# Cross-attention and linear-attention block on eight cores: order of the key projection, engine of the key softmax differences, place of the key reciprocal

## The chip, the cores and the metric

The kernel runs on all 8 cores of one Trainium2 chip, four cores to a die. A time is the device time of the slowest core, in microseconds (us). The cores exchange nothing: each computes 33 of a batch's 128 tokens (the first of them is the neighbour that the token mixing wants, and is dropped), with its own copy of the weights.

## The reference, cut to what matters

```
x = x + cross_attention(layernorm(x), ctx, ctx)     # 16 heads of 32, 2048 context rows
# second stage, per token l; H=16 heads, d,e in 32
c  = layernorm(x)
Q, K, V = c @ W_Q.T, c @ W_K.T, c @ W_V.T           # each [l, 16, 32]
sK = softmax(K over heads)                          # for each d
G  = einsum('lhd,lhe->lde', sK, V)
x  = x + einsum('lhd,lde->lhe', softmax(Q over d), G)
x  = x + gated_channel_mix(layernorm(x))            # token shift, squared relu, sigmoid gate
```

The second stage has no attention between tokens: for each token it multiplies three 16 x 32 matrices. The change lies in it.

## The kernel before, in words

Activations lie with features on the 128 partitions (512 features in KT = 4 tiles) and TQ = 33 tokens along the row. There is no planner: each engine has its own list of instructions, written out by hand and run in that order, and counts in semaphores tie the lists together. An engine that waits holds up everything behind it in its list.

The first 128 us are the cross-attention. Its output projection (L485) writes the residual in two halves; VectorE makes from each half the centred activations `cen` (L1048) and splits them in three bfloat16 parts, `cen_parts` (L811, L812). The variance is added later, as a factor on the projected keys and queries, so projections start from centred, unscaled data.

Second stage, TensorE's list: the value projection's first output tile (L551, instructions at L308), by halves of the input; the key projection in bfloat16 parts (L555, instructions at L320), 48 matmuls that wait for both halves; the variance (L302); the query projection, 48 matmuls (L320); the four maxima of the keys spread over partitions (L564); two more tiles of the value projection (L566); three matmuls of no use to the result, `stay_busy` (L294); the key softmax's sums, `ksum_mm` (L570); the last value tile (L572); four `stay_busy`; the head sums of the queries, `heads_mm` (L576); the transposes of the values (L585); four `stay_busy`; sK x Q per token (L593); and then the products with V (L604, L608), the mean (L612, L613), seven `stay_busy` and the channel mix (L620 on).

VectorE's list: sums of the parts (L1059, L1070), maxima, the key differences (L1078, L1083), the query differences (L1080), the query sums and factors (L1086 to L1092), the reciprocal of the key sums `r_k` (L1094), the transposed queries `eq` (L1096, which signals `q_over`), four copies of `eq` times `r_k` into `q_t`, one for each 32 partitions (L1106), and the head column `q_heads` of `q_t` (L1103, L1109).

ScalarE's list: standard deviation (L646), exponentials of the queries (L761, two), exponential of the keys (L763), four copies of the keys into `k_t` (L767), four copies of the values into `v_t` (L771), the rows `v_rows` (L774, L776). The copies move 32 partitions each to partitions 0 to 31, since the per-token products have heads in the row. The transposes at L585 wait for all four `v_t` copies. GpSimd has finished its list before the second stage begins.

Of the kernel before, what the change touches and what calls it, by code (L numbers as in the profile page):

```python
# [27 lines left out]
KT = D // P  # L28
# [16 lines left out]
TP = 96  # L45
# [14 lines left out]
PARTS = 3  # L60
# [5 lines left out]
def perceiver(nc, x, cols, consts, bv, wq, wkt, ctx_t, ctx_r, wv, wo, w_q, w_k, w_v, f_k, f_r, f_v, out):  # L66
    with ExitStack() as ctx:
# [63 lines left out]
        w_sb = {n: place(n + "_sb", [P, KT, D]) for n in TAIL_WEIGHTS}  # L131
        w_parts = {n: place(n + "_parts", [P, PARTS, KT, D], BF16) for n in ("w_q", "w_k")}
# [23 lines left out]
        k_t = place("k_t", [P, TQ, HPT, KT])  # L156
        q_t = place("q_t", [P, TQ, H + 1])
# [9 lines left out]
        mixed = place("mixed", [P, 2, KT, TQ])  # L167

        cen_parts = place("cen_parts", [P, PARTS, KT, TP])
        q_heads = place("q_heads", [P, TQ])  # L170
        v_sum = place("v_sum", [P, NG + 1])
        v_mask = place("v_mask", [P, NG, TG])
        share = place("share", [P, TQ])
# [3 lines left out]
        cen = cen_parts[:, 0, :, :]  # L177
# [10 lines left out]
        k_sum = place("k_sum", [P, KT, TQ])  # L188
        sq = place("sq", [P, KT, TQ])
        std = place("std", [P, 4, TQ])  # L190
        q_tr = place("q_tr", [P, KT, TB])
        q_mx = place("q_mx", [P, KT, TB // HD])
        q_over = place("q_over", [P, KT, TB // HD])
        eq = place("eq", [P, KT, TB])
        rstd_row = place("rstd_row", [P, TB])
        rstd_col = place("rstd_col", [P, TB])
        ek = place("ek", [P, KT, TQ])
        km = place("km", [P, 2, TP])
# [12 lines left out]
            "c_set ct_hi_set ct_lo_set cr_hi_set cr_lo_set qk_mm s_set top_set tr_mm dg_set bc_mm sub_set p_set "  # L211
            "p_hi_set p_lo_set acc_set acc_scaled pv_mm pv_last sum_mm u_act u_dve o_mm a_set bv_added y_mm y_mean_mm "
            "res_half wo_sum wo_mean x1_set cen_split mix_split relu_split proj_q proj_k proj_v km_set spread_mm "
            "ek_sub ek_exp eq_sub eq_exp ksum_mm k_rows q_over q_rows v_rows_t vt_mm v_copied g_mm g_set "
            "g_last_set q_heads heads_mm share_set h_mean h_added h_mm o_last_set x2_set r_mixed mix_k k_mm r_mm "
            "gate_set f_mm fin_set zero_set stored").split()}
        in_ct = [sem(f"in_ct{i}") for i in range(len(CT_LOADS))]
# [9 lines left out]
        def over(a, n):  # L227

            return a.unsqueeze(2).to_broadcast([a.shape[0], a.shape[1], n])

        def tiles_over(a, n):

            return a.unsqueeze(1).to_broadcast([a.shape[0], n, a.shape[1]])
# [50 lines left out]
        def _(pe):  # L284
# [19 lines left out]
            def project(bank, w, src, outs=range(KT), ins=range(KT)):  # L304

                for m in outs:
                    for kt in ins:
                        last = pe.matmul(ps[:, bank, m * TP:(m + 1) * TP], w[:, kt, m * P:m * P + P], src[:, kt, :],  # L308
                                         start=kt == 0, stop=kt == KT - 1)
                return last  # L310

            def project_parts(bank, name, x, outs=range(KT)):


                w = w_parts[name]
                for m in outs:
                    for part in range(PARTS):
                        o = ps[:, bank, (m * PARTS + part) * TQ:(m + 1) * PARTS * TQ]
                        for kt in range(KT):
                            last = pe.matmul(o, w[:, part, kt, m * P:m * P + P], upper(x[:, 0:PARTS - part, kt, 0:TQ]),  # L320
                                             start=part == 0 and kt == 0, stop=part == PARTS - 1 and kt == KT - 1)
                return last

            def channel_values_first():
# [219 lines left out]
            output_half(1)  # L544


            pe.wait_ge(in_w["w_v"], 16)
            pe.wait_ge(S["pad_set"], 1)
            for h in range(2):
                pe.wait_ge(S["cen_set"], 2 + h)  # L550
                project(4, w_sb["w_v"], cen, range(1), range(h * KT // 2, (h + 1) * KT // 2))  # L551
            pe.wait_ge(part_set["w_k"], 4)
            pe.wait_ge(rest_set["w_k"], 2 * KT)
            pe.wait_ge(S["cen_split"], 2)
            project_parts(3, "w_k", cen_parts).then_inc(S["proj_k"], 1)  # L555
            variances(1, 1)
            pe.wait_ge(part_set["w_q"], 4)
            pe.wait_ge(rest_set["w_q"], 4)
# [4 lines left out]
            for j in range(HPT):  # L563
                last = pe.matmul(ps[:, 5, j * TP:(j + 1) * TP], const[:, C_SPREAD + j, :], km[:, 0, :], start=True, stop=True)  # L564
            last.then_inc(S["spread_mm"], 1)
            project(4, w_sb["w_v"], cen, range(1, 3))  # L566
            stay_busy(3, 6)

            pe.wait_ge(S["ek_exp"], 1)
# [16 lines left out]
            last.then_inc(S["vt_mm"], 1)  # L586
            stay_busy(4, 0)

            pe.wait_ge(S["k_rows"], HPT)
            pe.wait_ge(S["q_rows"], HPT)  # L590
            pe.wait_ge(S["q_heads"], 1)
            for g in range(NG):
                last = pe.matmul(ps[:, 2 + g // 2, g % 2 * GW:(g % 2 + 1) * GW], k_flat[:, g * P:(g + 1) * P],  # L593
# [39 lines left out]
        def _(act):  # L633
# [121 lines left out]
            deviation(1)  # L755
            load_table(ACT.Exp)

            act.wait_ge(S["eq_sub"], 1)
            for b in range(TB // HD):
                o = q_tr[:, :, b * HD:(b + 1) * HD]  # L760
                act.activation(o, o, ACT.Exp, scale=rstd_col[:, b * HD:b * HD + 1]).then_inc(S["eq_exp"], 1)  # L761
            act.wait_ge(S["ek_sub"], 1)
            act.activation(ek[:, :, :], ek[:, :, :], ACT.Exp).then_inc(S["ek_exp"], 1)  # L763

            act.wait_ge(S["ek_exp"], 1)
            for j in range(HPT):
                act.activation(k_t[0:HD, :, j, :], ek[HD * j:HD * (j + 1), :, :].rearrange("p m t -> p t m"),  # L767
                               ACT.Copy).then_inc(S["k_rows"], 1)
            act.wait_ge(S["proj_v"], 1)
            for j in range(HPT):  # L770
                act.activation(v_t[0:HD, :, j, :], ps[HD * j:HD * (j + 1), 4, 0:KT * TP].rearrange("p (m t) -> p t m", m=KT)[:, 0:TQ, :],  # L771
# [20 lines left out]
        def _(dve):  # L792
            chain = [0]

            def mark(ins):

                chain[0] += 1
                ins.then_inc(S["dve_chain"], 1)
                return chain[0]

            def link(ins):

                dve.wait_ge(S["dve_chain"], mark(ins))
# [22 lines left out]
            def over_tiles(bank):  # L826
                return ps[:, bank, 0:KT * TQ].rearrange("p (m t) -> p t m", m=KT)
# [224 lines left out]
            for h, o in enumerate(halves):  # L1052
# [10 lines left out]
            dve.tensor_reduce(km[:, 0, 0:TQ], k_sum[:, :, :].rearrange("p m t -> p t m"), AX_X, ALU.max).then_inc(S["km_set"], 1)  # L1063
            dve.wait_ge(S["std_set"], 2)
            link(dve.reciprocal(rstd_row[:, 0:TQ], std[:, 2, :]))
            link(dve.transpose(rstd_col[:, :], rstd_row[:, :]))

            q_rows = q_tr[:, :, :].rearrange("p m (b d) -> p (m b) d", d=HD)
            dve.wait_ge(S["proj_q"], 1)
            link(dve.tensor_reduce(q_sum[:, :, 0:TQ], sum_of_parts(2), AX_X, ALU.add))  # L1070
            q_turned = mark(dve.transpose(q_tr[:, :, :], q_sum[:, :, :]))
            dve.wait_ge(S["spread_mm"], 1)
            k_top = mark(dve.tensor_reduce(km[:, 1, 0:TQ], ps[:, 5, 0:HPT * TP].rearrange("p (j t) -> p t j", j=HPT)[:, 0:TQ, :],
                                           AX_X, ALU.max))
            dve.wait_ge(S["dve_chain"], q_turned)
            q_top = mark(dve.tensor_reduce(q_mx[:, :, :].rearrange("p m b -> p (m b)"), q_rows, AX_X, ALU.max))
            dve.wait_ge(S["dve_chain"], k_top)
            k_less = mark(dve.tensor_tensor(ek[:, :, :], k_sum[:, :, :], tiles_over(km[:, 1, 0:TQ], KT), ALU.subtract))  # L1078
            dve.wait_ge(S["dve_chain"], q_top)
            dve.tensor_tensor(q_rows, q_rows, over(q_mx[:, :, :].rearrange("p m b -> p (m b)"), HD),  # L1080
                              ALU.subtract).then_inc(S["eq_sub"], 1)
            dve.wait_ge(S["dve_chain"], k_less)
            dve.tensor_tensor(ek[:, :, :], ek[:, :, :], tiles_over(rstd_row[:, 0:TQ], KT), ALU.mult).then_inc(S["ek_sub"], 1)  # L1083

            dve.wait_ge(S["eq_exp"], TB // HD)
            link(dve.tensor_reduce(q_mx[:, :, :].rearrange("p m b -> p (m b)"), q_rows, AX_X, ALU.add))  # L1086
            link(dve.reciprocal(q_over[:, :, :], q_mx[:, :, :]))
            q_scale = mark(dve.tensor_tensor(q_over[:, :, :], q_over[:, :, :], tiles_over(rstd_col[:, 0:TB:HD], KT), ALU.mult))
            dve.wait_ge(S["ksum_mm"], 1)
            k_sums = mark(dve.tensor_reduce(km[:, 1, 0:TQ], over_tiles(7), AX_X, ALU.add))  # L1090
            dve.wait_ge(S["dve_chain"], q_scale)
            q_scaled = mark(dve.tensor_tensor(q_rows, q_rows, over(q_over[:, :, :].rearrange("p m b -> p (m b)"), HD), ALU.mult))  # L1092
            dve.wait_ge(S["dve_chain"], k_sums)
            r_k_set = mark(dve.reciprocal(r_k[:, :], km[:, 1, 0:TQ]))  # L1094
            dve.wait_ge(S["dve_chain"], q_scaled)
            dve.transpose(eq[:, :, :], q_tr[:, :, :]).then_inc(S["q_over"], 1)  # L1096
            dve.wait_ge(S["dve_chain"], r_k_set)
            dve.wait_ge(S["q_over"], 1)

            for j in range(HPT):  # L1100
                if j == HPT - 1:
                    dve.wait_ge(S["heads_mm"], 1)
                    heads_set = mark(dve.tensor_reduce(q_heads[0:HD, :], ps[0:HD, 6, 0:KT * TQ].rearrange("p (m t) -> p t m", m=KT),  # L1103
                                                       AX_X, ALU.add))
                o = slice(HD * j, HD * (j + 1))
                dve.tensor_tensor(q_t[0:HD, :, j * KT:(j + 1) * KT], eq[o, :, 0:TQ].rearrange("p m t -> p t m"), over(r_k[o, :], KT),  # L1106
                                  ALU.mult).then_inc(S["q_rows"], 1)
            dve.wait_ge(S["dve_chain"], heads_set)
            dve.tensor_tensor(q_t[0:HD, :, H], q_heads[0:HD, :], r_k[0:HD, :], ALU.mult).then_inc(S["q_heads"], 1)  # L1109

            dve.wait_ge(S["v_copied"], 1)
            v_sums = mark(dve.tensor_reduce(v_sum[:, 0:NG], v_rows[:, 0:NG, 0, :], AX_X, ALU.add))
# [110 lines left out]
        def _(pool):  # L1223
# [47 lines left out]
                pool.memset(parts[:, i, :, 0, TQ + 2:TQ + 3], 0.0)  # L1271
            pool.memset(cen[:, :, TQ:TP], 0.0).then_inc(S["pad_set"], 1)


# [53 lines left out]
```

## Time and profile before

| what | value |
|---|---|
| times of the runs | 162.3, 162.67, 163.75 us, median 162.67 |
| profiled execution, own time | 162.81 us |
| its slowest core, span | 161.0 us (core 5), 1.81 us of the time lie outside the span |
| spans of the eight cores | 156.6 to 161.0 us |
| busy shares of core 5 | TensorE 93%, VectorE 75%, ScalarE 51%, GpSimd 18% |

A span runs from a core's first to its last instruction. Times in rows are microseconds from the core's own start, so the same step lies at another moment on another core: the second stage starts with L1048 at 127.6 us on core 4 and at 131.6 us on core 6. Everything below is read on core 5 unless a core is named. A row of several instructions of one engine shows the first start and the busy time of all of them; instructions of one engine overlap a little.

### The profile page before, as it was taken

To read this page: it belongs to the slowest core of one execution; us is meant where nothing else is said; L and a number is where in the kernel's file an instruction comes from. 1 tells how busy PE (TensorE), PEld (TensorE's weight loads), DVE (VectorE), ACT (ScalarE), POOL (GpSimd) and SP (SyncE) were. 2 spreads that over 40 slices of the span, in tenths; PEclk is the share of its full clock that TensorE was granted. 3 is DMA by queue.
4 is the path that set the end of the run, shared out by engine and by line. 5 is a ranking of instruction groups with operands and counts; after the bars stand their busy time and mean duration, and the time that the engine had idled before them with its cause. 6 is when DMAs were issued, how large, how long until landed. Compare 5 with 4: busy or idle time off the path is not lost.

```text
span 161.0 us, 3111 instructions; the slowest of 8 cores (156.6 to 161.0 us)
## 1 busy us (share of the span) xinstructions
PE 149.2 (93%) x1281; PEld 143.3 (89%) x1281; DVE 120.4 (75%) x220; ACT 81.3 (51%) x138; POOL 29.3 (18%) x41
## 2 busy tenths in 40 slices
PE   7399999998999999999999999999884899989992
PEld 7299999998998999999999999999874799856892
DVE  0335956679699999793999889999895355877484
ACT  3405474676686488712855832850936104555310
POOL 3040000000000000020000094019999600000000
PEclk9957999999999999999999999999998799997799
DMA  4999999991000000049998001507150000000000
GB/s 52 273 248 421 326 313 352 350 342 69 2 2 4 0 0 0 4 155 287 305 297 326 2 4 24 236 0 265 16 244 0 0 2 4 4 0 0 0 4 17
DMA packets 4189, 19.93 MB, mean 124 GB/s; under 512 B 848, under 2 KB 976, under 8 KB 2256
## 3 DMA queue, kind: packets, MB, share of 16 engines
q1 hardware_dynamic: 4176, 19.74, 37.7%
q8 instruction: 10, 0.16, 0.4%
q14 instruction: 3, 0.02, 0.1%
HBM read 19.68 MB, written 0.07 MB: 123 GB/s over the span
## 4 chain that ended last, share of the span: by engine, by line
PE 63%; DVE 23%; ACT 5%; DMA 4%; issue 3%; SPq 0%; DVEq 0%; ACTq 0%
PE ps L372 9%; PE ps L376 8%; PE ps L368 8%; PE ps L412 5%; PE ps L406 5%; PE ps L407 5%; DMA wq_sb<-in_wq 4%; PE ps L494 4%; PE ps L308 3%; DVE f_r_sb L818 3%; DVE f_r_parts L824 3%; PE ps L344 3%; PE ps L294 3%; PE ps L320 2%; DVE rs L904 2%
## 5 line engine op out<-in xcount | busy, mean ns | idle before, releaser
L406 PE MATMUL ps<-p_hi,cr_hi 128*128 128x264 f32 x120 | 31.0, 289 | 0.0
L407 PE MATMUL ps<-p_hi,cr_lo 128*128 128x264 f32 x120 | 30.4, 284 | 0.0
L407 PEld LDWEIGHTS ps<-p_hi,cr_lo 128*128 128x128 f32 x120 | 22.7, 189 | 0.0
L406 PEld LDWEIGHTS ps<-p_hi,cr_hi 128*128 128x128 f32 x120 | 22.6, 188 | 0.0
L372 PE MATMUL ps<-qp_hi,ct_lo 128*128 128x264 f32 x128 | 20.9, 285 | 0.5 <-DVE ct_lo L850 0.5
L368 PE MATMUL ps<-qp_hi,ct_hi 128*128 128x264 f32 x128 | 21.3, 288 | 0.0
L376 PE MATMUL ps<-qp_lo,ct_hi 128*128 128x264 f32 x128 | 20.7, 283 | 0.0
L666 ACT ACTIVATE sc<-ps 128x264 f32<-128x264 f32 x32 | 12.5, 391 | 14.6 <-PE ps L376 13.9
L412 PE MATMUL ps<-p_lo,cr_hi 128*128 128x264 f32 x120 | 19.5, 284 | 0.0
L372 PEld LDWEIGHTS ps<-qp_hi,ct_lo 128*128 128x128 f32 x128 | 17.6, 188 | 0.7 <-DVE ct_lo L850 0.7
L368 PEld LDWEIGHTS ps<-qp_hi,ct_hi 128*128 128x128 f32 x128 | 17.6, 188 | 0.1
L376 PEld LDWEIGHTS ps<-qp_lo,ct_hi 128*128 128x128 f32 x128 | 17.6, 188 | 0.0
L412 PEld LDWEIGHTS ps<-p_lo,cr_hi 128*128 128x128 f32 x120 | 16.6, 188 | 0.0
L679 ACT ACTIVATE p_hi<-sc 128x528 fp32r<-128x528 f32 x16 | 10.2, 640 | 9.7 <-PE ps L412 9.5
L889 DVE TENSOR_TENSOR p_lo<-sc,p_hi 128x528 fp32r<-128x528 f32 x16 | 11.5, 720 | 1.4 <-ACT p_hi L679 1.1
L850 DVE TENSOR_TENSOR ct_lo<-ct_raw,ct_hi 128x1024 fp32r<-128x1024 f32 x8 | 9.8, 1224 | 3.7 <-ACT ct_hi L650 3.7
L866 DVE TENSOR_TENSOR top<-top,sc 128x528 f32<-128x528 f32 x12 | 8.6, 715 | 4.2 <-ACT sc L666 4.1
L672 ACT ACTIVATE sc<-sc 128x528 f32<-128x528 f32 x16 | 10.1, 640 | 2.3 <-DVE sc L885 2.3
L650 ACT ACTIVATE ct_hi<-ct_raw 128x1024 fp32r<-128x1024 f32 x8 | 8.4, 1054 | 5.4 <-DMA ct_raw<-in_ctx_t 5.4
L1236 POOL TENSOR_TENSOR res<-x_t,colt 128x132 f32<-128x132 f32 x1 | 0.6, 619 | 57.7 <-PE ps L376 57.7
L885 DVE TENSOR_TENSOR sc<-sc,shift 128x528 f32<-128x528 f32 x16 | 10.8, 703 | 0.2
L856 DVE TENSOR_TENSOR cr_lo<-cr_raw,cr_hi 128x1024 fp32r<-128x1024 f32 x8 | 9.8, 1222 | 1.0 <-ACT cr_hi L655 0.9
(202 smaller groups left out, 274.9 us busy)
## 6 DMA issues: line engine op xcount, KB each, us to landing
cr_raw<-in_ctx_r SPq DMA_DIRECT2D x4, 1024.0 KB, 23.1
ct_raw<-in_ctx_t SPq DMA_DIRECT2D x3, 1024.0 KB, 15.5
wq_sb<-in_wq SPq DMA_DIRECT2D x4, 256.0 KB, 6.7
wkt_sb<-in_wkt SPq DMA_DIRECT2D x2, 512.0 KB, 9.7
ct_raw<-in_ctx_t SPq DMA_DIRECT2D x2, 512.0 KB, 9.8
w_q_sb<-in_w_q SPq DMA_DIRECT2D x1, 1024.0 KB, 7.3
w_k_sb<-in_w_k SPq DMA_DIRECT2D x1, 1024.0 KB, 10.1
wv_sb<-in_wv SPq DMA_DIRECT2D x1, 1024.0 KB, 13.2
```

The source lines that it names most:

```text
L368: pe.matmul(o, ct_hi[:, t, kt, :], qp_hi[:, kt, c], start=kt == 0, stop=False)
L372: pe.matmul(o, ct_lo[:, t, kt, :], qp_hi[:, kt, c], start=False, stop=False)
L376: last = pe.matmul(o, ct_hi[:, t, kt, :], qp_lo[:, kt, c], start=False, stop=kt == KT - 1)
L406: pe.matmul(o, cr_hi[:, t, d], hi, start=t == 0, stop=False)
L407: pe.matmul(o, cr_lo[:, t, d], hi, start=False, stop=False)
L412: last = pe.matmul(o, cr_hi[:, t, d], lo, start=False, stop=t == NKT - 1)
L666: act.activation(sc[:, h, t, :], ps[:, n % 2, 0:HC], ACT.Copy).then_inc(S["s_set"], 1)
L672: act.activation(src, src, ACT.Exp, scale=SCALE).then_inc(S["p_set"], 1)
L679: act.activation(p_hi[:, g % SLOTS, :, :], sc[:, h, 2 * pair:2 * pair + 2, :], ACT.Copy).then_inc(S["p_hi_set"], 1)
L850: dve.tensor_tensor(ct_lo[:, o, :, :], ct_raw[:, o, :, :], ct_hi[:, o, :, :].bitcast(F32), ALU.subtract).then_inc(S["ct_lo_set"], 1)
L885: dve.tensor_tensor(o, o, tiles_over(shift[:, h, :], 2), ALU.add).then_inc(S["sub_set"], 1)
L889: dve.tensor_tensor(p_lo[:, h, 2 * pair:2 * pair + 2, :], sc[:, h, 2 * pair:2 * pair + 2, :], p_hi[:, (h * PAIRS + pair) % SLOTS, :, :].bi ...
```

## The change

The key projection goes ahead of the whole value projection and runs by halves of its input. The key differences move to GpSimd, in two instructions. ScalarE's key exponential goes ahead of the query exponentials. Two of four key copies go from ScalarE to GpSimd. The transposed queries are multiplied by the key reciprocal once (one instruction over 128 partitions), and `q_over` is signalled after that; the copies of the queries then are plain copies, two on VectorE and two on ScalarE. The buffer `q_heads` goes, its reduction writes into `q_t`.

```diff
@@ TensorE
-            for h in range(2):
-                pe.wait_ge(S["cen_set"], 2 + h)
-                project(4, w_sb["w_v"], cen, range(1), range(h * KT // 2, (h + 1) * KT // 2))
-            pe.wait_ge(S["cen_split"], 2)
-            project_parts(3, "w_k", cen_parts).then_inc(S["proj_k"], 1)
+            for h in range(2):
+                pe.wait_ge(S["cen_split"], h + 1)
+                last = project_keys(range(h * KT // 2, (h + 1) * KT // 2))
+            last.then_inc(S["proj_k"], 1)
...
-            project(4, w_sb["w_v"], cen, range(1, 3))
+            pe.wait_ge(in_w["w_v"], 16)
+            pe.wait_ge(S["pad_set"], 1)
+            project(4, w_sb["w_v"], cen, range(3))
             stay_busy(3, 6)
             pe.wait_ge(S["ek_exp"], 1)
@@ new function: the matmuls of project_parts in another order, one start for the bank
+            def project_keys(ins):
+                w, x = w_parts["w_k"], cen_parts
+                for m in range(KT):
+                    for part in range(PARTS):
+                        o = ps[:, 3, (m * PARTS + part) * TQ:(m + 1) * PARTS * TQ]
+                        for kt in ins:
+                            last = pe.matmul(o, w[:, part, kt, m * P:m * P + P], upper(x[:, 0:PARTS - part, kt, 0:TQ]),
+                                             start=m == part == kt == 0, stop=m == kt == KT - 1 and part == PARTS - 1)
+                return last
@@ ScalarE
+            act.wait_ge(S["ek_sub"], 2)
+            act.activation(ek[:, :, :], ek[:, :, :], ACT.Exp).then_inc(S["ek_exp"], 1)
             act.wait_ge(S["eq_sub"], 1)
             (query exponentials)
-            act.wait_ge(S["ek_sub"], 1)
-            act.activation(ek[:, :, :], ek[:, :, :], ACT.Exp).then_inc(S["ek_exp"], 1)
-            for j in range(HPT):
+            for j in range(HPT // 2):
                 act.activation(k_t[0:HD, :, j, :], ...
+            act.wait_ge(S["q_over"], 1)
+            for j in range(HPT // 2, HPT):
+                act.activation(q_t[0:HD, :, j * KT:(j + 1) * KT], eq[HD * j:HD * (j + 1), :, 0:TQ].rearrange("p m t -> p t m"),
+                               ACT.Copy).then_inc(S["q_rows_act"], 1)
             act.wait_ge(S["proj_v"], 1)
             (four copies into v_t)
@@ VectorE
-            k_less = mark(dve.tensor_tensor(ek, k_sum, tiles_over(km[:, 1, 0:TQ], KT), ALU.subtract))
-            dve.tensor_tensor(ek, ek, tiles_over(rstd_row[:, 0:TQ], KT), ALU.mult).then_inc(S["ek_sub"], 1)
...
-            dve.transpose(eq[:, :, :], q_tr[:, :, :]).then_inc(S["q_over"], 1)
+            q_back = mark(dve.transpose(eq[:, :, :], q_tr[:, :, :]))
+            dve.wait_ge(S["dve_chain"], max(r_k_set, q_back))
+            dve.tensor_tensor(eq[:, :, 0:TQ], eq[:, :, 0:TQ], tiles_over(r_k[:, :], KT), ALU.mult).then_inc(S["q_over"], 1)
-            for j in range(HPT):
-                (before the last: q_heads reduced from heads_mm)
-                dve.tensor_tensor(q_t[0:HD, :, j * KT:(j + 1) * KT], eq[o, :, 0:TQ]..., over(r_k[o, :], KT), ALU.mult)
-            dve.tensor_tensor(q_t[0:HD, :, H], q_heads[0:HD, :], r_k[0:HD, :], ALU.mult)
+            for j in range(HPT // 2):
+                dve.tensor_copy(q_t[0:HD, :, j * KT:(j + 1) * KT], eq[o, :, 0:TQ]...)
+            dve.wait_ge(S["heads_mm"], 1)
+            dve.tensor_reduce(q_t[0:HD, :, H], ps[0:HD, 6, 0:KT * TQ]..., AX_X, ALU.add)
@@ GpSimd, at the end of its list
+            pool.wait_ge(S["k_top"], 1)
+            pool.tensor_tensor(ek, k_sum, tiles_over(km[:, 1, 0:TQ], KT), ALU.subtract).then_inc(S["ek_sub"], 1)
+            pool.wait_ge(S["ek_sub"], 1)
+            pool.tensor_tensor(ek, ek, tiles_over(rstd_row[:, 0:TQ], KT), ALU.mult).then_inc(S["ek_sub"], 1)
+            pool.wait_ge(S["ek_exp"], 1)
+            for j in range(HPT // 2, HPT):
+                pool.tensor_copy(k_t[0:HD, :, j, :], ek[HD * j:HD * (j + 1), :, :].rearrange("p m t -> p t m"))
```

## Rows read from the trace of the kernel before

**Rows 1.** Cores: span in us and mean granted clock.
```profile
core 5: 161.0 us, clock 0.957
core 6: 160.6 us, clock 0.979
```

**Rows 2.** Chain of waits, core 5: start us, us, engine, line.
```profile
141.21 0.27 ACT v_t L771
...
142.88 0.97 PE ps L294 x4
143.85 1.12 PE ps L593 x8
```

**Rows 3.** TensorE in order of time, core 5: start us, us.
```profile
131.06 1.17 PE L308 MATMUL ps<-cen_parts,w_v_sb 128*128 128x96 f32 x8
132.16 1.95 PE L320 MATMUL ps<-cen_parts,w_k_parts 128*128 128x99 bf16 x48
...
136.07 1.11 PE L564 MATMUL ps<-km,const 128*128 128x96 f32 x8
137.02 1.95 PE L308 MATMUL ps<-cen_parts,w_v_sb 128*128 128x96 f32 x16
138.80 0.81 PE L294 MATMUL ps<-w_q_parts 128*128 128x512 bf16 x3
139.45 0.44 PE L570 MATMUL ps<-ek,const 128*128 128x132 f32 x2
...
142.42 0.46 PE L585 MATMUL ps<-const,v_t 32*128 32x32 f32 x5 [0.58 <-ACT v_t L771]
```

**Rows 4.** VectorE in order of time, core 5.
```profile
130.96 0.23 DVE L812 TENSOR_TENSOR cen_parts<-cen_parts 128x66 f32<-128x66 f32 x1
...
137.30 0.26 DVE L1073 TENSOR_REDUCE km<-ps 128x33 f32<-128x132 f32 x1
...
137.80 0.28 DVE L1078 TENSOR_TENSOR ek<-k_sum,km 128x132 f32<-128x132 f32 x1
...
139.18 0.42 DVE L1086 TENSOR_REDUCE q_mx<-q_tr 128x8 f32<-128x256 f32 x1 [0.55 <-ACT q_tr L761]
...
140.16 0.41 DVE L1092 TENSOR_TENSOR q_tr<-q_tr,q_over 128x256 f32<-128x256 f32 x1
...
140.76 0.39 DVE L1096 STREAM_TRANSPOSE eq<-q_tr 128x256 f32<-128x256 f32 x1
141.25 1.16 DVE L1106 TENSOR_TENSOR q_t<-eq,r_k 32x132 f32<-32x132 f32 x3
...
143.05 0.20 DVE L1109 TENSOR_TENSOR q_t<-q_heads,r_k 32x33 f32<-32x33 f32 x1
```

**Rows 5.** ScalarE in order of time, core 5.
```profile
138.46 0.69 ACT L761 ACTIVATE q_tr<-q_tr,rstd_col 128x128 f32<-128x128 f32 x2 [1.59 <-DVE q_tr L1080]
139.05 0.30 ACT L763 ACTIVATE ek<-ek 128x132 f32<-128x132 f32 x1
139.38 1.80 ACT L767 ACTIVATE k_t<-ek 32x132 f32<-32x132 f32 x4
141.21 1.16 ACT L771 ACTIVATE v_t<-ps 32x132 f32<-32x132 f32 x4
```

**Rows 6.** GpSimd's groups by shape: busy us, mean ns of one.
```profile
L1245 POOL TENSOR_TENSOR w_k_sb<-w_k_sb,w_k_parts 128x512 f32<-128x512 f32 x4 | 5.9, 1514 | 23.0 <-PE ps L412 23.0
...
L1236 POOL TENSOR_TENSOR res<-x_t,colt 128x132 f32<-128x132 f32 x1 | 0.6, 619 | 57.7 <-PE ps L376 57.7
```

**Rows 7.** VectorE in order of time, earlier stretch of core 5.
```profile
117.16 1.11 DVE L1029 TENSOR_TENSOR res_cen<-res,std 128x132 f32<-128x132 f32 x1
```

**Rows 8.** TensorE in order of time, core 5, after the mean.
```profile
147.15 3.13 PE L294 MATMUL ps<-w_q_parts 128*128 128x512 bf16 x7
```

**Rows 9.** The same stretch of core 6.
```profile
148.33 1.69 PE L294 MATMUL ps<-w_q_parts 128*128 128x512 bf16 x7
```

**Rows 10.** Core 5 by stretch; PEclk is the granted clock.
```profile
147.30:150.30 3.00, 3.00 (x9) 1.31 (x8) 1.66 (x6) 1.52 (x3) 0.00 (x0) 0.50 0.00 0
```

More of the change, by code:

```diff
@@ L169, in perceiver @@
         cen_parts = place("cen_parts", [P, PARTS, KT, TP])
-        q_heads = place("q_heads", [P, TQ])
         v_sum = place("v_sum", [P, NG + 1])
@@ L213, in perceiver @@
             "res_half wo_sum wo_mean x1_set cen_split mix_split relu_split proj_q proj_k proj_v km_set spread_mm "
-            "ek_sub ek_exp eq_sub eq_exp ksum_mm k_rows q_over q_rows v_rows_t vt_mm v_copied g_mm g_set "
+            "ek_sub ek_exp eq_sub eq_exp ksum_mm k_rows k_rows_pool q_over q_rows q_rows_act k_top v_rows_t vt_mm v_copied g_mm g_set "
             "g_last_set q_heads heads_mm share_set h_mean h_added h_mm o_last_set x2_set r_mixed mix_k k_mm r_mm "
@@ L544, in _ @@
             output_half(1)
-            pe.wait_ge(in_w["w_v"], 16)
-            pe.wait_ge(S["pad_set"], 1)
-            for h in range(2):
-                pe.wait_ge(S["cen_set"], 2 + h)
-                project(4, w_sb["w_v"], cen, range(1), range(h * KT // 2, (h + 1) * KT // 2))
             pe.wait_ge(part_set["w_k"], 4)
             pe.wait_ge(rest_set["w_k"], 2 * KT)
-            pe.wait_ge(S["cen_split"], 2)
-            project_parts(3, "w_k", cen_parts).then_inc(S["proj_k"], 1)
+            for h in range(2):
+                pe.wait_ge(S["cen_split"], h + 1)
+                last = project_keys(range(h * KT // 2, (h + 1) * KT // 2))
+            last.then_inc(S["proj_k"], 1)
             variances(1, 1)
@@ L587, in _ @@
             stay_busy(4, 0)
-            pe.wait_ge(S["k_rows"], HPT)
-            pe.wait_ge(S["q_rows"], HPT)
+            pe.wait_ge(S["k_rows"], HPT // 2)
+            pe.wait_ge(S["k_rows_pool"], HPT // 2)
+            pe.wait_ge(S["q_rows"], HPT // 2)
+            pe.wait_ge(S["q_rows_act"], HPT // 2)
             pe.wait_ge(S["q_heads"], 1)
@@ L1065, in _ @@
             link(dve.reciprocal(rstd_row[:, 0:TQ], std[:, 2, :]))
-            link(dve.transpose(rstd_col[:, :], rstd_row[:, :]))
+            rstd_turned = mark(dve.transpose(rstd_col[:, :], rstd_row[:, :]))
+            dve.wait_ge(S["dve_chain"], rstd_turned)
             q_rows = q_tr[:, :, :].rearrange("p m (b d) -> p (m b) d", d=HD)
@@ L1072, in _ @@
             dve.wait_ge(S["spread_mm"], 1)
-            k_top = mark(dve.tensor_reduce(km[:, 1, 0:TQ], ps[:, 5, 0:HPT * TP].rearrange("p (j t) -> p t j", j=HPT)[:, 0:TQ, :],
-                                           AX_X, ALU.max))
+            dve.tensor_reduce(km[:, 1, 0:TQ], ps[:, 5, 0:HPT * TP].rearrange("p (j t) -> p t j", j=HPT)[:, 0:TQ, :],
+                              AX_X, ALU.max).then_inc(S["k_top"], 1)
             dve.wait_ge(S["dve_chain"], q_turned)
[L1076 to L1079, printed above, removed]
+            link(dve.tensor_reduce(q_mx[:, :, :].rearrange("p m b -> p (m b)"), q_rows, AX_X, ALU.max))
             dve.tensor_tensor(q_rows, q_rows, over(q_mx[:, :, :].rearrange("p m b -> p (m b)"), HD),
                               ALU.subtract).then_inc(S["eq_sub"], 1)
-            dve.wait_ge(S["dve_chain"], k_less)
-            dve.tensor_tensor(ek[:, :, :], ek[:, :, :], tiles_over(rstd_row[:, 0:TQ], KT), ALU.mult).then_inc(S["ek_sub"], 1)
             dve.wait_ge(S["eq_exp"], TB // HD)
@@ L1089, in _ @@
             dve.wait_ge(S["ksum_mm"], 1)
+            dve.wait_ge(S["ek_sub"], 1)
             k_sums = mark(dve.tensor_reduce(km[:, 1, 0:TQ], over_tiles(7), AX_X, ALU.add))
@@ L1095, in _ @@
             dve.wait_ge(S["dve_chain"], q_scaled)
-            dve.transpose(eq[:, :, :], q_tr[:, :, :]).then_inc(S["q_over"], 1)
-            dve.wait_ge(S["dve_chain"], r_k_set)
+            q_back = mark(dve.transpose(eq[:, :, :], q_tr[:, :, :]))
+            dve.wait_ge(S["dve_chain"], max(r_k_set, q_back))
+            dve.tensor_tensor(eq[:, :, 0:TQ], eq[:, :, 0:TQ], tiles_over(r_k[:, :], KT), ALU.mult).then_inc(S["q_over"], 1)
             dve.wait_ge(S["q_over"], 1)
-            for j in range(HPT):
[L1101 to L1104, printed above, removed]
+            for j in range(HPT // 2):
                 o = slice(HD * j, HD * (j + 1))
[L1106 to L1109, printed above, removed]
+                dve.tensor_copy(q_t[0:HD, :, j * KT:(j + 1) * KT], eq[o, :, 0:TQ].rearrange("p m t -> p t m")).then_inc(S["q_rows"], 1)
+            dve.wait_ge(S["heads_mm"], 1)
+            dve.tensor_reduce(q_t[0:HD, :, H], ps[0:HD, 6, 0:KT * TQ].rearrange("p (m t) -> p t m", m=KT),
+                              AX_X, ALU.add).then_inc(S["q_heads"], 1)
             dve.wait_ge(S["v_copied"], 1)
@@ L1272, in _ @@
             pool.memset(cen[:, :, TQ:TP], 0.0).then_inc(S["pad_set"], 1)
+            pool.wait_ge(S["k_top"], 1)
+            pool.tensor_tensor(ek[:, :, :], k_sum[:, :, :], tiles_over(km[:, 1, 0:TQ], KT), ALU.subtract).then_inc(S["ek_sub"], 1)
+            pool.wait_ge(S["ek_sub"], 1)
+            pool.tensor_tensor(ek[:, :, :], ek[:, :, :], tiles_over(rstd_row[:, 0:TQ], KT), ALU.mult).then_inc(S["ek_sub"], 1)
+            pool.wait_ge(S["ek_exp"], 1)
+            for j in range(HPT // 2, HPT):
+                pool.tensor_copy(k_t[0:HD, :, j, :], ek[HD * j:HD * (j + 1), :, :].rearrange("p m t -> p t m")).then_inc(S["k_rows_pool"], 1)
 def kernel(**inputs):
```

## The prediction

> **What bounds the kernel now.** I read the cores first [rows 1]: the slowest has a span of 161.0 us and its own time is 162.81, so 1.81 us lie outside the span; core 6 comes 0.4 us behind. Then the chain of waits in the stretch that the change touches [rows 2]: the copies of the values into `v_t` on ScalarE, the transposes (L585), four `stay_busy` matmuls (L294), and the per-token products (L593). No VectorE step stands there, though VectorE ends its last `q_heads` (L1109) at 143.05 + 0.20 = 143.25 [rows 4] and the products need it: at that time TensorE is still in the four `stay_busy`, and reaches L593 at 143.85. So what the second stage waits for is when ScalarE ends the `v_t` copies: 141.21 + 1.16 = 142.37 [rows 5]. From the start of the first `v_t` copy to L593 it is 143.85 - 141.21 = 2.64 us, and nothing in the change shortens it. The copies start at 141.21 because ScalarE has until then two query exponentials, the key exponential and four `k_t` copies without a gap [rows 5]. The question for every part of the change is therefore: when does ScalarE now get to its first `v_t` copy?
>
> **The order on TensorE.** The eight value instructions between 131.06 and 132.16 go behind the key maxima; the key projection starts when the first half is split, 130.96 + 0.23 = 131.19 [rows 4], plus some 0.1 for the signal: 131.3 instead of 132.16 [rows 3], 0.86 earlier. The second half's split is done before the first 24 matmuls are (1.80 us for 48 from row to row, so 0.9 for 24, to 132.2), since it was done before 132.16. Variance, query projection and L564 follow without idle time, so they move by 0.86 too: L564 to 135.21. Then the value projection has 24 instructions where it had 16: 1.78 us for 16 (137.02 to 138.80) is 0.111 each, 0.89 more. The `stay_busy` at 138.80 and the key sums at 139.45 [rows 3] come at 139.48: +0.03. The 0.86 gained is paid back before `ksum_mm`, because the moved block is put between the maxima and the sums in a list that had no room there. Everything on VectorE behind `ksum_mm` (the reduction L1090, then L1092 at 140.16, the reciprocal, the transpose at 140.76 [rows 4]) stands where it was, if the query chain is not late. No DMA is moved; the weights waited for have long landed, and GpSimd and SP have nothing queued behind.
>
> **The key differences on GpSimd.** VectorE's spread maximum ended at 137.30 + 0.26 = 137.56, now at 136.70. GpSimd's only row of the same size and kind is 0.62 (L1236, 132 elements with a broadcast operand) [rows 6]; the four larger ones are 1.51 for 512 elements, 2.9 ns an element, which would be 0.39. I take 0.62: 136.8 to 137.42, and with 0.1 for its own semaphore 137.52 to 138.14. ScalarE then does the key exponential (0.30) and the queries' (0.69) [rows 5]: 138.2 to between 139.0 and 139.2, where the queries ended at 138.46 + 0.69 = 139.15 before. So the query chain on VectorE (L1086, 139.18 [rows 4]) doesn't move, and its 0.86 is used up as well: GpSimd's two instructions cost 1.24 plus signals where VectorE's pair cost 0.28 each, and the key exponential now stands ahead of the queries'. The ends: at 0.39 each the queries are 0.4 early and wait for `ksum_mm`, a gain of nothing; above 0.62 each is paid in full.
>
> **Ports.** VectorE's L1029, 132 elements from two buffers in SBUF, took 1.11 us while GpSimd ran a tile instruction [rows 7]; L1078, the same kind and size with GpSimd idle, took 0.28 [rows 4]. So a two-operand instruction of VectorE beside one of GpSimd can lose 0.83. Here L1080 runs beside the two differences, but has room: it released the query exponentials at 138.46 [rows 5], so now by 137.6, and they are not begun before 138.5; L1088 and L1092 may run beside GpSimd's two new `k_t` copies, from 138.6 to 139.2 or 139.8. I count nothing for it, since L1092 starts at 140.16 behind them, and keep 0.83 as the upper end. The Trainium skill, page "SBUF — State Buffer", section "Who interferes with whom", says that a VectorE instruction with two SBUF inputs and a GpSimd instruction that reads SBUF exclude each other, the later one waiting for the whole of the earlier. The row above agrees. By that rule L1080, coming second, would wait for the first difference (to 137.4) and hold the second one back by its own length; the queries would be late by some 0.25, and the time 164.3 instead of 164.1.
>
> **ScalarE's new order.** Two `k_t` copies remain (0.46 each: 1.83 from row to row for four [rows 5]) and end at about 140.1. Then ScalarE waits for `q_over`. This is the added wait, and queued behind it are the two `q_t` copies and all four `v_t` copies, on which the whole chain hangs. `q_over` was 140.76 + 0.39 = 141.15 [rows 4]; now comes the multiplication over 128 partitions, the size of L1078: 0.03 + 0.28, so 141.46, and with a signal (0.1, as between L1096's end and L1106) 141.56. Two `q_t` copies of `k_t`'s size and source: 2 x 0.46 = 0.92, to 142.48. The first `v_t` copy starts there instead of at 141.21: **+1.27 us**. The lower end: at the pace of the `v_t` copies, 1.16 / 4 = 0.29 each, it would be +0.93; a copy from SBUF is nearer to `k_t`'s, so 0.46 is taken.
>
> **What VectorE saves** lies beside this. Its three copies took 1.16 [rows 4], the head sums, the fourth copy and L1109 until 143.25; now two copies (0.39 each, the size of L1106, at most) and one reduction end at about 142.7, some 0.5 earlier, while TensorE comes to L593 only at 143.85 + 1.27. The last two `k_t` copies on GpSimd have until then as well. So this part gives nothing.
>
> **The sum.** Moved value block +0.03, differences 0, ScalarE's wait and copies +1.27: +1.3. From the profiled execution, 162.81 + 1.3 = 164.1. That is 1.4 above the median of the runs shown (162.67), which the profiled execution exceeds by 0.14.
>
> **The rivals.**
> *GpSimd late.* If the two differences with signals take longer than from 136.8 to 138.2, or a port conflict falls on the query chain, L1086 and all up to `q_over` shift by the excess. One conflict is 0.83: 162.81 + 1.3 + 0.83 = 164.9. For it: rows 7; against: L1092 has GpSimd's copies mostly behind it.
> *The clock.* In core 5 the seven `stay_busy` behind the mean took 3.13 us, in core 6 1.69 [rows 8, 9], and the granted clock there was 0.50, the 1.2 GHz level [rows 10]: 1.44 us, though TensorE had no long pause before (0.58 us ahead of L585 [rows 3]). The change makes that pause about 1.7 us, as the head sums end near 142.0 and L585 starts at 143.69. If a core such as 6, which had no loss, now has it, the end is 160.6 + 1.3 + 1.44 + 1.81 = 165.2. The Trainium skill, page "TensorE: Matmul & The Clock Gate", section "HAM oscillation — how this bites in real kernels", speaks of longer pauses than this one as what drops the clock; core 5 fell without one, so the row decides and the rival stands.
> *Not slower.* If L593 in truth waited for VectorE's `q_t` (143.25 is only 0.5 ahead of it) and the `v_t` copies had room, the reciprocal done once would count: 0.5, and up to 0.86 with the earlier maxima, so 162.3 down to 161.5. It needs `q_over` by 140.3, so that `v_t` starts at 141.2 again, and `ksum_mm`, which lies 2.1 ahead of `q_over`, by 138.2. The idle time ahead of L585, released by ScalarE's `v_t` [rows 3], speaks against it.
> *Not what it says.* If the halves don't start early (another order in the bank, a later split), the maxima come 0.86 later and with them GpSimd's pair and the queries: +1.3 + 0.86, 165.0.
>
> **How the numbers follow.** My forecast has 0.57, the clock 0.20, GpSimd 0.14, not slower 0.05, the last 0.04. A measurement of this kernel tells a difference from none at about 1%, so from 161.0 to 164.3 it is "the same"; the forecast lies just inside, with about a third of its own spread (copy 0.93 to 1.27, ports 0.2) above. Slower by over 1%: 0.19 of the forecast, and nearly all of the clock, GpSimd and the last, some 0.28: 0.47. Faster by over 1%: 0.03. The range of 8 in 10 reaches below to +0.93 less the 0.4 by which the fastest run lies under the median, with some room for the "not slower" case, 162.8, and above past the clock case with a port conflict, 166.0.
>
> **What would show it.** Right: L320's first instruction near 131.3 on core 5, `ksum_mm` near 139.5 with the value block ahead of it; ScalarE idle for over a microsecond, released by VectorE's multiplication; L771 behind the `q_t` copies; VectorE done with `q_t` well before TensorE's L593; from the end of the first half's split to L593 12.7 us before (131.19 to 143.85), 13.9 after. Wrong: `v_t` copies released by the value projection rather than by `q_over`; an idle VectorE behind GpSimd; or another share of cores with the half clock behind the mean, which moves the slowest core by 1.4 us either way.

## The result: slower, and the larger part is TensorE's clock

| | before | after |
|---|---|---|
| median of the runs | 162.68 us (162.3 to 163.75) | 168.33 us (166.49 to 169.27) |
| profiled execution | 162.81 us | 167.73 us |
| slowest core, span | 161.0 us (core 5) | 165.9 us (core 2) |

The ratio after to before is 1.026, 95% interval 1.016 to 1.037; measured again later, on chip 14 (e8), the same kernel gave 1.032 (1.023 to 1.040). The comparisons leave disturbed executions out, so a ratio isn't the quotient of the medians.

The cores of the kernel after; before, they lay between 156.6 and 161.0:

```profile
core 0: 161.1 us, clock 0.979
...
core 2: 165.9 us, clock 0.938
...
core 7: 159.9 us, clock 0.989
```

TensorE of core 2 in order of time, the lines that answer to [rows 3, 8]:

```profile
132.09 1.96 PE L331 MATMUL ps<-cen_parts,w_k_parts 128*128 128x99 bf16 x48
...
136.95 2.85 PE L307 MATMUL ps<-cen_parts,w_v_sb 128*128 128x96 f32 x24
...
140.28 0.39 PE L580 MATMUL ps<-ek,const 128*128 128x132 f32 x2
...
142.30 0.49 PE L586 MATMUL ps<-eq,const 128*128 128x132 f32 x2
144.39 0.46 PE L595 MATMUL ps<-const,v_t 32*128 32x32 f32 x5 [1.60 <-ACT v_t L787]
...
145.75 2.18 PE L605 MATMUL ps<-q_t,k_t 32*128 32x136 f32 x8
...
148.02 2.08 PE L616 MATMUL ps<-g_m,v_rows 128*128 128x128 f32 x8
...
152.05 2.77 PE L293 MATMUL ps<-w_q_parts 128*128 128x512 bf16 x6 [0.33 <-issue]
```

The zero of each core is its own, so I count from the end of the first half's split: 131.94 here, 131.19 on core 5 before [rows 4]. "The split" is this moment from here on. The key projection starts 0.15 after it. The value block is one piece of 24. The key sums stand at 8.34 after the split (8.26 before), the transposes at 12.45 (11.23 before), with a pause of 1.60 us ahead of them (0.58 before). By first instructions the products stand at 13.81 (12.60 before); the 13.9 and 12.7 of the prediction count from the end of the matmuls ahead of them. What was not so before is the duration behind it: eight product instructions take 2.18 us and the next eight 2.08, where the same rows of a core at full clock, such as core 7 below, have 1.19 and 1.13.

Core 7 had the same pause and lost nothing behind it:

```profile
142.88 0.46 PE L595 MATMUL ps<-const,v_t 32*128 32x32 f32 x5 [1.60 <-ACT v_t L787]
...
144.24 1.19 PE L605 MATMUL ps<-q_t,k_t 32*128 32x136 f32 x8
...
145.58 1.13 PE L616 MATMUL ps<-g_m,v_rows 128*128 128x128 f32 x8
...
147.60 1.68 PE L293 MATMUL ps<-w_q_parts 128*128 128x512 bf16 x7
```

The granted clock of core 2 by stretch (the third figure from the end):

```profile
145.70:152.50 6.80, 6.47 (x27) 5.56 (x28) 3.42 (x16) 1.91 (x6) 0.00 (x0) 0.50 0.00 0
152.50:156.00 3.50, 3.50 (x13) 2.31 (x12) 0.57 (x3) 0.41 (x2) 0.00 (x0) 0.50 0.00 0
```

0.50 is the 1.2 GHz level: about ten microseconds of it, from the start of the products until the channel mix has begun, where core 5 before had 3.4, and only behind the mean [rows 8, 10].

ScalarE, VectorE and GpSimd of core 2, in order of time, to be read against [rows 4, 5, 6]:

```profile
138.63 0.31 ACT L771 ACTIVATE ek<-ek 128x132 f32<-128x132 f32 x1 [1.83 <-POOL ek L1285]
138.85 0.68 ACT L775 ACTIVATE q_tr<-q_tr,rstd_col 128x128 f32<-128x128 f32 x2
139.44 0.87 ACT L779 ACTIVATE k_t<-ek 32x132 f32<-32x132 f32 x2
142.28 0.88 ACT L783 ACTIVATE q_t<-eq 32x132 f32<-32x132 f32 x2 [1.97 <-DVE eq L1110]
143.18 1.16 ACT L787 ACTIVATE v_t<-ps 32x132 f32<-32x132 f32 x4
```

```profile
137.85 0.45 DVE L1094 TENSOR_TENSOR q_tr<-q_tr,q_mx 128x256 f32<-128x256 f32 x1
...
141.94 0.30 DVE L1110 TENSOR_TENSOR eq<-eq,r_k 128x132 f32<-128x132 f32 x1
142.28 0.55 DVE L1114 COPY q_t<-eq 32x132 f32<-32x132 f32 x2
142.83 0.28 DVE L1116 TENSOR_REDUCE q_t<-ps 32x33 f32<-32x132 f32 x1
```

```profile
137.58 0.44 POOL L1283 TENSOR_TENSOR ek<-k_sum,km 128x132 f32<-128x132 f32 x1 [9.60 <-DVE km L1090]
138.10 0.51 POOL L1285 TENSOR_TENSOR ek<-ek,rstd_row 128x132 f32<-128x132 f32 x1
139.01 0.85 POOL L1288 COPY k_t<-ek 32x132 f32<-32x132 f32 x2 [0.41 <-ACT ek L771]
```

ScalarE is idle 1.97 us ahead of its query copies, released by VectorE's multiplication (L1110), and only then comes to `v_t`, 11.24 after the split (10.02 before).

**The sum, core 2 after against core 5 before:** the split 0.75 later (which lies ahead of the change and differs from core to core, 128.3 to 132.4 before); from the split to the transposes 12.45 against 11.23, +1.22; from the transposes to the end of the span 165.9 - 144.39 = 21.51 against 161.0 - 142.42 = 18.58, +2.93. Together 4.90, the difference of the spans. The last term is clock alone: at full clock that stretch is 159.9 - 142.88 = 17.02 on core 7 after, and it was 156.6 - 139.58 = 17.02 on core 4 before. So half clock cost core 5 before 1.56, and it costs core 2 after 4.49.

### The profile page after: what moved, and what is told of

The parts are those of the page before. It is cut to its first block, busy times and chain, and to the rows that moved or that the text cites. A ratio compares the mean times of both kernels' runs of the same rounds, so it can differ in the third digit from the quotient of the medians.

```text
span 165.9 us, 3110 instructions; the slowest of 8 cores (159.9 to 165.9 us)
## 1 busy us (share of the span) xinstructions
PE 153.1 (92%) x1279; PEld 146.8 (88%) x1281; DVE 119.5 (72%) x216; ACT 81.2 (49%) x138; POOL 31.0 (19%) x45
## 4 chain that ended last, share of the span: by engine, by line
PE 60%; DVE 23%; DMA 6%; ACT 4%; issue 4%; SPq 2%; DVEq 0%; ACTq 0%
PE ps L387 8%; PE ps L383 8%; PE ps L379 8%; DMA ct_raw<-in_ctx_t 6%; PE ps L423 5%; PE ps L417 5%; PE ps L418 5%; PE ps L307 4%; PE ps L293 3%; DVE f_r_sb L834 3%; DVE f_r_parts L840 3%; PE ps L459 2%; DVE rs L920 2%; DVE acc L914 2%; DVE cr_lo L872 1%
## 5 line engine op out<-in xcount | busy, mean ns | idle before, releaser
L691 ACT ACTIVATE p_hi<-sc 128x528 fp32r<-128x528 f32 x16 | 10.3, 641 | 9.7 <-PE ps L423 9.5
## 6 DMA issues: line engine op xcount, KB each, us to landing
wv_sb<-in_wv SPq DMA_DIRECT2D x1, 1024.0 KB, 12.7
```

Source lines behind the costliest of these rows:

```text
L691: act.activation(p_hi[:, g % SLOTS, :, :], sc[:, h, 2 * pair:2 * pair + 2, :], ACT.Copy).then_inc(S["p_hi_set"], 1)
```

## The experiments

Theory: ScalarE's order costs 1.2 us, and the pause that it opens in TensorE lets the clock fall, 3 to 4.5 us more on the cores it hits. Rival: the clock has another cause, the new order of the projections, GpSimd or a bad draw. The last column counts the cores of the profiled execution by their granted clock. "Long" is half clock that begins ahead of or in the products and lasts 6 us or more; "short" begins behind them and lasts 3 to 4 us. Half clock at the very end of a span is not counted.

| kernel | ratio to before (95%) | `v_t` / transposes / products after the split, us | pause | cores long / short |
|---|---|---|---|---|
| before | 1 | 10.02 / 11.24 / 12.60 | 0.58 | 0 / 4 |
| after | 1.026 (1.016 to 1.037) | 11.24 / 12.45 / 13.81 | 1.60 | 6 / 0 |
| after, again (e8) | 1.032 (1.023 to 1.040) | 11.24 / 12.46 / 13.81 | 1.60 | 6 / 0 |
| after, pause filled (e1) | 1.015 (1.008 to 1.022) | 11.25 / 12.46 / 13.82 | 0.10 | 0 / 1 |
| the same again (e9) | 1.002 (0.997 to 1.007) | 11.24 / 12.46 / 13.82 | 0.10 | 0 / 1 |
| after, three in the pause (e7) | none, median 166.47 against 163.85 | 11.25 / 12.46 / 13.82 | 0.96 | 2 / 1 |
| before, pause opened (e2) | none, median 169.76 against 167.33 | 10.02 / 11.24 / 12.60 | 0.45 and 0.72 | 6 / 0 |
| query part alone (e4) | 1.035 (1.027 to 1.043) | 11.23 / 12.44 / 13.80 | 1.60 | 8 / 0 |
| key part alone (e5) | 1.000 (0.995 to 1.006) | 9.63 / 10.84 / 12.23 | 0.16 | 0 / 1 |
| TensorE's order alone (e11) | 0.997 (0.994 to 1.001) | 9.63 / 10.85 / 12.23 | 0.16 | 0 / 2 |
| after, ScalarE's order mended (e3) | 0.997 (0.993 to 1.001) | 9.63 / 10.85 / 12.20 | 0.00 | 0 / 1 |
| mended, three steps (e6) | 0.988 (0.979 to 0.997) | 9.01 / 10.23 / 11.59 | 0.00 | 0 / 0 |
| e6, earlier pause filled (e10) | 0.984 (0.979 to 0.989) | 9.01 / 10.23 / 11.58 | 0.00 | 0 / 0 |

Products are those of a core at full clock where there is one. e1, e2, e4 and e5 ran on a chip whose cores were granted about 0.8 in long stretches of the cross-attention too (0.81 from 110 to 120 us on core 6 of e1); there the kernel before has a median of 167.33 and its times scatter by 6 us. The times of these four lie above the microseconds that were expected, and they are read by their stages. The kernel before has no profile from this chip; there e1 and e5, with pauses of 0.10 and 0.16, have no long half clock, and e2 and e4 have it on six and on eight cores.

**Fill the pause (e1, e9).**

```diff
 (behind heads_mm, kernel after)
+            stay_busy(7, 7)
```

> The changed kernel with seven more stay_busy matmuls right behind the head sums, which fill TensorE's pause of 1.6 us ahead of the transposes. Theory (the pause lets TensorE's clock fall to 1.2 GHz through the per-token products, and ScalarE's order costs 1.2 us by itself): no half clock during the per-token products, the transposes where they were in the changed kernel, time 163.5 to 164.5, ratio to before 1.005 to 1.011. Rival (the clock falls for another reason, such as the order of the projections): half clock as in the changed kernel, 167 to 169.

> The changed kernel with the seven stay_busy matmuls of e1_fill, on another chip. Theory: what is left is ScalarE's 1.2 us and the half clock behind the mean that the kernel before has too: from the first split to the end of the span 29.5 us (31.0 with that half clock), ratio 1.004 to 1.015. Rival: half clock through the products again, ratio over 1.02.

TensorE of core 2 of e1:

```profile
144.43 1.67 PE L293 MATMUL ps<-w_q_parts 128*128 128x512 bf16 x7
146.20 0.46 PE L596 MATMUL ps<-const,v_t 32*128 32x32 f32 x5
...
147.56 1.19 PE L606 MATMUL ps<-q_t,k_t 32*128 32x136 f32 x8
...
148.89 1.13 PE L617 MATMUL ps<-g_m,v_rows 128*128 128x128 f32 x8
```

The seven matmuls end at 146.10, the transposes come at 146.20, where they would have come anyway, and the products take 1.19 and 1.13 as before. No core of either profile has the long half clock: adding 1.5 us of useless work takes the 3 to 4.5 us away. From the split to the end of the span, most cores at full clock need 29.4 to 29.5 us in both (28.23 on core 6 before): ScalarE's 1.2 alone. e1's ratio lies above what was expected and e9's below, around 1.2 / 162.7 = 0.7%; I don't read more from them than that the clock's part is gone.

**Open a pause in the kernel before (e2).**

```diff
-            stay_busy(4, 6)
```

> The kernel before without the four stay_busy matmuls ahead of the head sums, so useless work alone is taken away and a pause of about 1.4 us opens ahead of the transposes; ScalarE and VectorE keep their order. Theory: half clock through the per-token products on most cores, 164.5 to 166.5 (ratio 1.01 to 1.02) though nothing was added. Rival (a pause of this length does nothing to the clock): 162.7 within 0.5.

TensorE of core 3:

```profile
144.54 0.49 PE L575 MATMUL ps<-eq,const 128*128 128x132 f32 x2 [0.45 <-DVE eq L1095]
145.75 0.46 PE L584 MATMUL ps<-const,v_t 32*128 32x32 f32 x5 [0.72 <-ACT v_t L770]
...
147.49 2.18 PE L592 MATMUL ps<-q_t,k_t 32*128 32x136 f32 x8
...
149.76 2.08 PE L603 MATMUL ps<-g_m,v_rows 128*128 128x128 f32 x8
```

Every step of ScalarE and VectorE stands where it stood, transposes at 11.24; only useless work is gone, and six of eight cores run the products at half clock, two of them (6 and 7) from the second eight on. The order of the projections and GpSimd are those of the kernel before, so they can't be the cause. I had expected one pause of about 1.4; it was two short ones, 0.45 and 0.72, with the head sums between them. The time, 169.76 against 167.33, points the same way, but this comparison gave no ratio.

**Three instead of seven (e7), and the change again (e8).**

> The changed kernel with three stay_busy matmuls behind the head sums instead of seven: the pause goes from 1.6 to about 1.0 us. Theory: fewer cores at half clock than in the changed kernel and more than with seven, ratio 1.01 to 1.025. Rival (any further matmul clears it, or only a closed pause does): as with seven, or as the changed kernel.

> The changed kernel itself once more, as the measure for the others on this chip. Theory: half clock through the per-token products on most cores, from the end of the first half's split to the end of the span 29.5 us on a core without the half clock and 32.5 to 34.0 with it, ratio to before 1.02 to 1.035. Rival (the first measurement was a bad draw of clocks): ratio 1.005 to 1.01.

e8 has half clock on six cores again, so the first measurement was no bad draw. I had expected too low a price: from the split to the end of the span two cores at full clock need 29.5 us as expected, but core 3 needs 167.5 - 131.91 = 35.6 where 34.0 was the most expected; its half clock lasts 13.7 us. In e7 the pause is 0.96 and two cores have the long half clock, one the short one: between 0 and 6. The length of the pause alone doesn't decide it: cores with the same instructions at the same distances differ, and what tells them apart stays open.

**The two parts alone (e4, e5), and TensorE's order alone (e11).**

```diff
 (e4, kernel before: the new query part, with ScalarE's list)
             (four copies into k_t)
+            act.wait_ge(S["q_over"], 1)
+            (two copies into q_t)
             (four copies into v_t)
 (e5, kernel after: the query part of before; ScalarE without the wait and its two copies)
 (e11, kernel before: project_keys by halves, then project(4, w_sb["w_v"], cen, range(3)) behind the maxima)
```

> The query part of the change alone on the kernel before: reciprocal multiplied in once, q_over behind it, two copies on ScalarE ahead of the value copies; projections and key softmax as before. Theory: the first value copy starts 1.2 to 1.3 us later, the pause ahead of the transposes is about 1.7 us, the clock falls: 166.5 to 168.5, all of the change's loss. Rival (the key part carries the loss): 162.7 to 164.0.

> The key part of the change alone: projection by halves ahead of the value block, differences on GpSimd, key exponential first, two key copies on GpSimd; queries as before. Theory: no pause ahead of the transposes, value copies start when the value projection ends, 0.4 us earlier than before, then VectorE's query copies are last: 162.0 to 162.8. Rival: 165 or more, with half clock through the products.

> The kernel before with TensorE's part of the change alone: key projection by halves ahead of the whole value block, everything else as before. Theory: keys 0.8 us earlier, key sums at 8.3 us after the first split as before (8.26), products at 12.6, pause and clock as before: ratio 0.998 to 1.003. Rival (the moved block is worth something by itself): 0.995 or less; or it costs the clock: above 1.01.

ScalarE of core 5 of e4, and of core 5 of e11:

```profile
140.58 1.80 ACT L768 ACTIVATE k_t<-ek 32x132 f32<-32x132 f32 x4
142.72 0.88 ACT L772 ACTIVATE q_t<-eq 32x132 f32<-32x132 f32 x2 [0.34 <-DVE eq L1103]
143.61 1.17 ACT L776 ACTIVATE v_t<-ps 32x132 f32<-32x132 f32 x4
```

```profile
137.82 1.80 ACT L778 ACTIVATE k_t<-ek 32x132 f32<-32x132 f32 x4
140.07 1.16 ACT L782 ACTIVATE v_t<-ps 32x132 f32<-32x132 f32 x4 [0.45 <-PE ps L308]
```

The query part carries the whole loss: its wait of 0.34 and two copies (0.88) put the first `v_t` copy 1.22 later, and all eight cores fall to half clock. The key part alone starts `v_t` 0.39 earlier than before, and e11 shows that TensorE's order alone does exactly that: both have products 12.23 after the split. So GpSimd and the moved key exponential add nothing. In the whole change the products stand at 13.81, where the query part alone has 13.80: `v_t` waits behind `q_over` there, and the gain of TensorE's order is lost. e11 also corrects an expectation of mine: I had the products at 12.6. ScalarE's chain starts with the queries 0.83 earlier (6.44 after the split against 7.27) and gains until it runs into the end of the value projection (the 0.45 of idle time ahead of `v_t`); only `ksum_mm` stays where it was. A gain of 0.37 us is 0.2%, and neither ratio tells it from 1.

**ScalarE's order mended (e3).**

```diff
 (kernel after)
+            act.wait_ge(S["proj_v"], 1)
+            (four copies into v_t)
             act.wait_ge(S["q_over"], 1)
             (two copies into q_t)
-            act.wait_ge(S["proj_v"], 1)
-            (four copies into v_t)
```

> The changed kernel with one pair of ScalarE's steps exchanged: the four value copies ahead of the wait for q_over and the two query copies. Theory: value copies start when the value projection ends, 9.6 us after the first split (10.0 before, 11.2 in the changed kernel), products at 12.2 (12.6, 13.8), no pause, clock as in the kernel before: ratio 0.995 to 1.0. Rival (ScalarE's order is not what binds): ratio above 1.01.

```profile
141.11 1.16 ACT L783 ACTIVATE v_t<-ps 32x132 f32<-32x132 f32 x4 [1.26 <-PE ps L307]
142.29 0.87 ACT L787 ACTIVATE q_t<-eq 32x132 f32<-32x132 f32 x2
```

ScalarE of core 1: `v_t` goes first, the query copies follow without a wait. Exchanging two steps takes the ratio from 1.032 to 0.997 on the same chip: 1.6 us earlier products, no pause, no long half clock.

**A better version (e6, e10).**

```diff
 (e6 = e3 and:)
-            stay_busy(3, 6)          # ahead of ksum_mm
 (ScalarE: the two query exponentials ahead of the key exponential again)
 (e10 = e6 and, in head_output(1, 0), behind the bias matmuls:)
+                    pe.wait_ge(part_set["w_q"], 2)
+                    stay_busy(12, 7)
```

> As e3_order, and the query exponentials again ahead of the key exponential, and without the three stay_busy matmuls ahead of the key sums. Theory: key sums at 7.7 us after the first split instead of 8.3, value copies at 8.9, products at 11.5, pause under 0.3 us, so 1.1 us less than before on a core with full clock: ratio 0.99 to 0.996. Rival (the removed matmuls cost the clock as in e2_pause): 1.01 or more, with half clock through the products.

> e6_best with twelve stay_busy matmuls in another pause, the 2.8 us in which TensorE waits for VectorE's u_sb at about 120 to 123 us, behind which most cores run at half clock for 3 to 7 us. Theory (a pause lets the clock fall there too): no half clock between 120 and 130 us, the first split at most 131 us on every core, ratio 0.97 to 0.987. Rival (the clock falls there for another reason, such as the load of all cores): half clock as in e6_best, ratio 0.985 to 0.995.

TensorE of core 1 of e6:

```profile
135.97 2.84 PE L307 MATMUL ps<-cen_parts,w_v_sb 128*128 128x96 f32 x24
138.65 0.42 PE L579 MATMUL ps<-ek,const 128*128 128x132 f32 x2
...
141.18 0.46 PE L594 MATMUL ps<-const,v_t 32*128 32x32 f32 x5
...
142.54 1.19 PE L604 MATMUL ps<-q_t,k_t 32*128 32x136 f32 x8
...
145.90 1.68 PE L293 MATMUL ps<-w_q_parts 128*128 128x512 bf16 x7
```

The key sums follow the value block without the filler, 7.70 after the split. Unlike e2's, these removed matmuls leave no pause, and no core falls: what counts is the pause, not the count of fillers. e6 also shows what a port conflict costs. GpSimd's copies into `k_t` now lie beside VectorE's multiplication of `q_over` by `rstd_col`, which takes 0.42 on all eight cores instead of 0.17. On core 1 it begins 0.01 after the second of the two copies has begun (138.76), and it ends 0.03 after that copy (139.16):

```profile
138.77 0.42 DVE L1098 TENSOR_TENSOR q_over<-q_over,rstd_col 128x8 f32<-128x8 f32 x1
```

Nothing waits for those 0.25 us here, since `v_t` hangs on the value projection.

From the split to the end of the span it is 27.2 to 27.4 us on all eight cores, 28.2 at best before; the ratio of 0.988 is a little better than the expected 0.990 to 0.996. e10 closes the other pause, 2.8 us at about 122 us, in which TensorE waits for `u_sb`. TensorE of core 2, first in e6, then in e10:

```profile
124.27 0.72 PE L459 MATMUL ps<-u_sb,wv_sb 128*128 128x132 f32 x4 [2.78 <-DVE u_sb L1052]
```

```profile
121.66 2.75 PE L293 MATMUL ps<-w_q_parts 128*128 128x512 bf16 x12
124.60 0.72 PE L461 MATMUL ps<-u_sb,wv_sb 128*128 128x132 f32 x4 [0.19 <-DVE u_sb L1054]
```

Core 0 between 124 and 131 us in e6, and in e10:

```profile
124.00:131.00 7.00, 5.67 (x26) 5.68 (x27) 2.54 (x6) 2.42 (x3) 5.94 (x9) 0.55 0.00 0
```

```profile
124.00:131.00 7.00, 6.28 (x81) 5.84 (x81) 3.41 (x15) 0.44 (x2) 2.98 (x8) 1.00 0.01 4
```

In e6 all eight cores have half clock of 3 us or more between 122 and 132 us, in e10 none. The slowest span of e10 is 158.6 us. On that core, 2, the split ends at 131.34, a little past the 131 that I had expected as the most. Both versions beat the kernel before; e10's gain over e6 was not measured side by side.

## Why the prediction was wrong

- **TensorE's order: right.** Halves 0.15 behind the split (forecast 0.11), `ksum_mm` +0.08 (forecast +0.03).
- **GpSimd: right in its effect.** The two differences took 0.44 and 0.51 (forecast 0.62 each); the queries' exponentials ended 0.37 earlier than before, and waited for `ksum_mm`: nothing gained.
- **Ports: no cost here.** VectorE's two-operand L1094 (137.85 to 138.30) overlaps GpSimd's L1283 (137.58 to 138.02) and took 0.45, where the same instruction took 0.42 with GpSimd idle. The rule of the Trainium skill that I weighed, page "SBUF — State Buffer", section "Who interferes with whom", would have it begin when GpSimd's ends; the measurement decides. The loss that the prediction feared does exist, in another pair, which meets in e6 (above); there the trace agrees with the rule. In the changed kernel that multiplication takes 0.17, as before.
- **ScalarE's order: right.** +1.22 against a forecast of +1.27: wait, 2 x 0.44 for the copies (0.46), 0.30 for the multiplication (0.28). A core at full clock is where a forecast of +1.3 puts it: 28.23 + 1.3 = 29.5 us from the split to the end, measured 29.5 on cores 0 and 7.
- **VectorE's saving: right.** It was done with `q_t` at 143.11, 2.6 us ahead of the products.
- **The step that failed is the clock's.** The sum, 162.81 + 1.3 = 164.1, has no term for it; it stood as a rival, "The change makes that pause about 1.7 us". The pause came (1.60), but I gave the consequence a chance of 0.20 and a price of 1.44 us, on one core. It hit six of eight cores, with 3.0 to 4.5 us, and 6.1 on one core of e8. The price was read from seven filler matmuls behind the mean, the only place where the trace of before showed the half clock in this stage; with a pause ahead of the products it begins there, the products take nearly twice as long (2.18 for 1.19, 2.08 for 1.13), and it lasts 6.8 to 10.2 us instead of 3.4. As to the chance: rows 8 and 10 show one core, but in the trace of before four of eight cores (1, 3, 5, 7) have that half clock, with a pause of 0.58. I weighed the fall as if it were rare, and with eight cores and the slowest counting, one fall is enough. At the measured price the rival gives 162.8 + 1.3 + 2.9 (4.49 less the 1.56 that core 5 had already) = 167.0, and 167.8 with the split 0.75 later; measured 167.73. That the pause is the cause is what e1, e9 and e2 show; which cores fall, and for how long, none of them explains.
- The Trainium skill, page "TensorE: Matmul & The Clock Gate", section "HAM oscillation — how this bites in real kernels", which I held against the rival, speaks of longer pauses than these; here 1.60, 0.96, and 0.45 with 0.72 were enough, and the measurement decides.

## What to carry to other kernels

When a change adds a wait, ask not only who is late, but how long TensorE then stands idle, and what the clock did at the nearest pause already there: a wait of 1.2 us cost up to 5.8 us on a core (34.0 from the split to the end against 28.2), and 7.4 on one core of e8. Where the slowest of eight cores counts, a fall that takes some cores must be priced as certain. In an in-order list, a wait for a late result goes behind every step that is already free to run; and filler matmuls should stand in the pauses, not in front of work that is ready: from e3 to e6, where three of them go and the query exponentials come first again, the key sums stand 0.64 earlier and the products 0.61.

## What the hardware showed that I had not expected

Long half clock came after a single pause as short as 0.96 us (two cores of eight) and after 0.45 and 0.72 close together (six), and never where the pause was 0.17 or less. The short one behind the mean stayed on one core of e3 with the pause at 0.00, and on none of e6 and e10. A core that has fallen by the products stays at half clock for 6.8 to 13.7 us, though TensorE of core 2 after was busy for 9.97 of 10.3 us of it. One two-operand VectorE instruction ran beside a GpSimd one at 0.45 instead of 0.42 us, another (e6) took 0.42 instead of 0.17 and ended with GpSimd's copy. ScalarE's copy of 32 x 132 takes 0.44 us from SBUF and 0.29 from PSUM; GpSimd's takes 0.43, VectorE's 0.28.
